# Two-stage normalize-and-convolve kernel: Y's first eviction before Y's statistics, and POOL makes one of Y's fp32 copies

### What does this kernel compute?

```python
# x: (4, 96, 128, 128) fp32; w1, w3, w5: (96, 1, k, k); w: (1, 1, 3, 3)
def gn(v):            # 32 groups of 3 channels
    g = v.reshape(B, 32, 3, H, W)
    m = mean(g, axis=(2, 3, 4)); s = var(g, axis=(2, 3, 4))
    return ((g - m) / sqrt(s + 1e-5)).reshape(v.shape)

h = gn(x)
x = x + alpha[0] * h + alpha[1] * dw1(h) + alpha[2] * dw3(h) + alpha[3] * dw5(h)   # stage X
x = x + conv3(gn(x)) + b                                                           # stage Y, same 3x3 for all channels
```

### Which lines change?

In 14 of the 16 units of Y (1 to 14) the fp32 copy of the last batch is computed by POOL instead of ACT, in a fifth tile slot. DVE evicts Y's channel 0 ahead of `y_stats` instead of behind it. ACT carries channel 0 over after Y's first batch instead of after its third. TensorE's mean product moves from step 1 of X's channel 0 to step 9, its variance product from step 7 of channel 0 to step 5 of channel 1 (a channel of X has 15 steps of four products).

```diff
-        gn_f = sb("gn_f", [P, 2 * NF, CG, 2, W])
+        gn_f = sb("gn_f", [P, 2 * NF + 1, CG, 2, W])
...
+        def by_pool(s, i, b):
+
+            return s == Y and 1 <= i < LAST and b == NB - 1
...
-                    conv(X, i, 0, None, i + 2 if i > 2 else None)
-                    conv(X, i, 1)
+                    conv(X, i, 0, None, i + 2 if i > 2 else None, 9, None)
+                    conv(X, i, 1, None, i + 2 if i > 2 else None, None, 5)
...
-                        if k >= NF:
+                        if k >= NF and not by_pool(s, i, b):
                             act.wait_ge(lo_done[s], k - NF + 1)
...
-                        nc.scalar.activation(gn_f[:, f_slot(s, i, b), :, :, :], src, ACT.Identity, **by)
+                        if not by_pool(s, i, b):
+                            nc.scalar.activation(gn_f[:, f_slot(s, i, b), :, :, :], src, ACT.Identity, **by)
...
-                    normalize(Y, j - 1, (0, 1, 2))
+                    normalize(Y, j - 1, (0,))
                     cross_over(y, 0)
-                    normalize(Y, j - 1, (3,))
+                    normalize(Y, j - 1, (1, 2, 3))
                     cross_over(y, 1)
...
+                        if by_pool(s, last, NB - 1):
+                            dve.wait_ge(f_last_done, last)
...
+                evacuate(Y, y, 0)
+                if i < NU:
                     y_stats(i)
-                evacuate(Y, y, 0)
...
                     k = NB * i + b
+                    if by_pool(s, i, b):
+                        n = q_of(s, i)
+                        pool.wait_ge(affine_ready, n + 1)
+                        pool.wait_ge(lo_done[s], k)
+                        nc.gpsimd.tensor_scalar(gn_f[:, f_slot(s, i, b), :, :, :], x_of(i)[:, b, :, :, :],
+                                                g_mul[:, n % 2, NB + b:NB + b + 1], g_add[:, n % 2, NB + b:NB + b + 1],
+                                                ALU.mult, ALU.add).then_inc(f_last_done, 1)
+                        pool.wait_ge(f_last_done, i)
                     pool.wait_ge(hi_done[s], k + 1)
```

More of the change, by code:

```diff
@@ L152, in preact_conv_stack @@
         lo_split_done = [sem(f"lo_split_done{s}") for s in "XY"]
+        f_last_done = sem("f_last_done")
         lo_done = [sem(f"lo_done{s}") for s in "XY"]
@@ L184, in f_slot @@
                 return (NF * s + b) % (2 * NF)
+            if by_pool(s, i, b):
+                return 2 * NF
             return NF * s + (NB * i + b) % NF
+        def by_pool(s, i, b):
+            return s == Y and 1 <= i < LAST and b == NB - 1
         def crossed(i, c):
```

### Where does the old version spend its time?

How to read it: one execution, slowest core, us unless ns; L and a number is a source line. 1 busy time by engine, 2 the same in 40 slices (tenths; PEclk the granted TensorE clock), 3 DMA queues, 4 the chain that set the end, 5 groups by cost and what they waited for, 6 DMA issues and landing times.

```text
span 417.9 us, 12579 instructions
## 1 busy us (share of the span) xinstructions
PE 316.2 (76%) x5206; PEld 271.2 (65%) x5206; DVE 318.4 (76%) x688; ACT 303.9 (73%) x372; POOL 261.9 (63%) x206
## 2 busy tenths in 40 slices
PE   2493777655979797779787798869897979896630
PEld 2362466544979776669676577667776879896420
DVE  7764889872898979688979597968887878599420
ACT  1317437099999998959998968987897989957220
POOL 6414335068788877766877666877586778856511
PEclk9997598985999999989999999998998999999675
DMA  7579596201786769777886779676976517702955
GB/s 154 159 195 222 140 215 148 75 2 47 168 202 165 194 173 231 182 194 201 209 210 178 198 189 210 172 214 176 230 191 187 165 50 209 197 19 61 271 148 151
DMA packets 113213, 70.01 MB, mean 168 GB/s; under 512 B 4732, under 2 KB 110084, under 8 KB 113156
## 3 DMA queue, kind: packets, MB, share of 16 engines
q1 hardware_dynamic: 106464, 65.90, 62.0%
q10 hardware_dynamic: 6692, 3.30, 3.1%
HBM read 41.10 MB, written 28.09 MB: 166 GB/s over the span
## 4 chain that ended last, share of the span: by engine, by line
SPq 31%; DVE 31%; DMA 15%; PE 9%; issue 5%; ACT 4%; ACTq 2%; POOLq 0%; POOL 0%; DVEq 0%
DVE xt L698 15%; DVE stats L642 11%; PE ps L378 8%; SPq L238 7%; SPq L264 6%; DMA edge_scratch<-gnX 4%; SPq L251 4%; DMA edge_scratch<-gnY 4%; DMA xt<-in_x_dram 3%; SPq L216 3%; SPq L304 3%; SPq L224 2%; SPq L221 2%; SPq L217 2%; DMA haloX<-edge_scratch 2%
## 5 line engine op out<-in xcount | busy, mean ns | idle before, releaser
L378 PE MATMUL ps<-gnX,band 64*64 64x512 f16 x2880 | 186.2, 406 | 40.4 <-DVE xt L698 28.9
L378 PEld LDWEIGHTS ps<-gnX,band 64*64 64x64 f16 x2880 | 161.2, 189 | 61.3 <-issue 53.9
L698 DVE SCALAR_TENSOR_TENSOR xt<-ps,unscale,xt 128x512 f32<-128x512 f32 (+1 forms) x194 | 143.6, 747 | 45.3 <-PE ps L378 42.9
L868 POOL TENSOR_TENSOR gnX<-gn_f,gnX 128x768 f16<-128x768 f32 x60 | 92.6, 1543 | 56.6 <-ACT gnX L553 56.6
L642 DVE BATCH_NORM_STATS2 stats<-xt 128x6 f32<-128x384 f32 x256 | 121.1, 546 | 8.7 <-DMA xt<-in_x_dram 8.1
L552 ACT ACTIVATE gn_f<-xt,g_add,g_mul 128x768 f32<-128x768 f32 x120 | 122.1, 1017 | 4.9 <-DVE g_add L682 4.3
L378 PE MATMUL ps<-gnY,band 64*64 64x512 f16 x1728 | 107.8, 391 | 5.9 <-DVE xt L698 5.9
L868 POOL TENSOR_TENSOR gnY<-gn_f,gnY 128x768 f16<-128x768 f32 x60 | 92.6, 1543 | 31.1 <-ACT gnY L553 31.1
L378 PEld LDWEIGHTS ps<-gnY,band 64*64 64x64 f16 x1728 | 92.7, 188 | 16.2 <-issue 8.5
L877 POOL TENSOR_TENSOR xt<-xt,cross 128x512 f32<-128x512 f32 x47 | 61.6, 1312 | 48.7 <-ACT cross L562 48.6
L562 ACT ACTIVATE cross<-ps,unscale 64x512 f32<-64x512 f32 x94 | 64.1, 682 | 29.1 <-PE ps L378 27.5
(11 more groups left out here) (78 smaller groups left out, 96.6 us busy)
## 6 DMA issues: line engine op xcount, KB each, us to landing
out_dram<-xt SPq DMA_DIRECT2D x56, 384.0 KB, 4.8
xt<-in_x_dram SPq DMA_DIRECT2D x48, 384.0 KB, 5.8
band<-diag_scratch SPq DMA_DIRECT2D x48, 160.0 KB, 2.9
haloX<-edge_scratch SPq DMA_DIRECT2D x32, 185.2 KB
xt<-in_x_dram SPq DMA_DIRECT2D x20, 192.0 KB, 4.1
xt<-in_x_dram ACTq DMA_DIRECT2D x12, 192.0 KB, 4.2
out_dram<-xt SPq DMA_DIRECT2D x12, 192.0 KB, 3.8
haloY<-edge_scratch SPq DMA_DIRECT2D x30, 55.5 KB
```

Of the source, the lines that this page charges most:

```text
L378: mm = nc.tensor.matmul(ps[to, c, half, :], weights(rows, half), moving(rows, half), start=first, stop=last)
L698: ev = nc.vector.scalar_tensor_tensor(out=here, in0=ps[frm, c, half, :].rearrange("h (b w) -> h b w", b=NB), scalar=unscale[rows, at:at + ...
L868: nc.gpsimd.tensor_tensor(gn_lo[s][:, i % 2, :, b, :, PAD:PAD + W].rearrange("p e c w -> p c e w"), gn_f[:, f_slot(s, i, b), :, :, :], gn_ ...
```

### How long did it take before?

| | |
|---|---|
| runs | 423.22 and 424.8 us, median 424.01 us |
| profiled execution, time / span | 419.74 / 417.9 us |
| busy PE, DVE, ACT, POOL | 76%, 76%, 73%, 63% |
| mean busy share of all 16 DMA engines by the main queue | 62.0% |
| chain that ended last: SP's queue, DVE, DMA, PE, ACT | 31%, 31%, 15%, 9%, 4% |
| L552 ACT, fp32 copy of one batch (128x768) | 1017 ns, x120 |
| L868 POOL, low part of one batch (128x768) | 1543 ns, x120 |
| L877 POOL, cross add of one channel (128x512) | 1312 ns, x47 |
| L562 ACT, half of one channel's `cross` | 682 ns, x94 |

### What did the forecast say?

Bounds taken: TensorE's wait for DVE at a period's end, SP's queue in mid-span. Gains of 0 to 0.3 us in ten or so middle periods and about 0.5 us in five or so others, some 3 to 4 of 424, gave 421 us (411 to 431).

### What happened to the run time?

Slower: a run takes 1.2% more time than it did.

The changed kernel takes 427.33 us (median of 11 runs, 422.68 to 429.73); the kernel before, with the runs that stood beside it, 422.05 us (median of 10). The ratio is 1.0123, with a 95% interval of 1.007 to 1.0176: slower by 1.2%, where 421 us had been forecast. The profiled execution's span grew from 417.9 to 426.6 us.

The account below looks back on a forecast made before the run.

Parts of the forecast that it names:

- TensorE's wait for DVE at X's start goes: At a period's end, evicting Y's channel 0 before Y's statistics removes TensorE's wait; X begins up to 2.3 us sooner.
- Most of it is taken back by later products, which leave ACT's next copies no earlier: After X's start, mean and variance products come about 3 us later, so ACT's next copies are no earlier than before.
- the periods in which SP's queue has slack: The five or so periods before and behind the ten middle ones: about 0.5 us gained in each.
- within 2%: Whole kernel's time within 2% of before: chance 0.60, against 0.22 for faster and 0.18 for slower by over 2%.
- ACT's crossing of channel 1 may hold X's second channel: In ACT's order, the crossing of channel 1 now stands behind three batches and may hold X's second channel; no size given.
- POOL's pass delays Y's low part, and SP sends Y's edges late: Strongest slower case: low part 2 to 3 us late, 14 periods each 0.8 us longer, 435 us; no chance of its own.
- In the middle of the span SP's queue takes what is left: In the ten or so middle periods, SP issues almost without a break and no faster; gain only 0 to 0.3 us each.
- TensorE would reach the halo products sooner than their rows came: TensorE reaches X's halo products sooner, though already waiting for haloX in seven of ten periods, 11.3 us in all.
- put too high at 1.5 us: POOL's 14 more passes, each about 1.5 us, judged by its subtraction of the same size.

### Why was the prediction wrong?

The forecast was 421 us, about 3 us better than before; measured was a kernel 1.2% slower (ratio 1.0123, interval 1.007 to 1.0176).

**The main cause: what the early eviction gains at X's start is lost in the chain that closes the loop.** A period ends when DVE has the scales of the next normalization (the affine step), since ACT can't normalize the next unit of X without them. That chain runs from Y's statistics on DVE through TensorE's mean product, its variance product and ACT's square root. With the eviction of Y's channel 0 ahead of the statistics, these begin later, and the mean product, which stood at step 1 of X's channel 0, is put at step 9; the variance product goes from step 7 of channel 0 to step 5 of channel 1. X did begin sooner, 13.67 us behind the affine step in the median period instead of 16.81 us, but the affine step now came 8.70 us behind X's start instead of 3.80 us. The sum is a median period of 22.37 us instead of 20.61 us, and over the 13 middle periods 286.8 instead of 277.9 us, which is the growth of the span. Of the 4.9 us, 2.2 are those by which the mean product begins later behind X's start (2.45 instead of 0.29 us); the other 2.7 are those by which the variance product follows the mean product later (4.2 us behind it instead of 1.5 us).

The evidence: on the kernel before, the early eviction with its late mean product and with the variance product right behind channel 0, and no other part of the change, alone took 1.0103 of the time (1.0055 to 1.0151), and the changed kernel with its variance product put there took 1.0102 (1.0053 to 1.0152). POOL's pass alone (the fp32 copy of one batch of Y) took 1.0024 (0.9975 to 1.0073). The two products in their late places alone, without the early eviction, took 1.0422 (1.0326 to 1.0518), in large part because TensorE's granted clock was low behind X's start in 10 of 13 periods (8.2 us or more to the affine step there, 6.6 us in the other three); in the changed kernel it was 1.00 in 12 of 13. The early eviction and the late mean product are one thing: with the products at their old steps TensorE would stand still until the statistics are through, and that wasn't tried.

**"TensorE's wait for DVE at X's start goes": right.** 19.2 us in ten periods fell to 1.0 us.

**"Most of it is taken back by later products, which leave ACT's next copies no earlier": right in kind, and the step that failed.** The mean and variance products were put at about 3 us later behind X's start, and that was taken to cancel a gain of up to 2.3 us. In the changed kernel the variance product, the later of the two, began 4.9 us later behind X's start (6.70 instead of 1.79 us), and the affine step with it (8.70 against 3.79 us): the delay is larger than the gain, not equal to it. The sum then went wrong by its own terms as well: it gave the periods in which SP's queue has slack a gain of 0.5 us each, though a gain of 2.3 us and a delay of 3 us leave a loss. The periods without a wait for transfers did lose: of the 13 middle ones the kernel before had four at full clock in which TensorE waited for no halo rows, and they went from 20.05, 20.09, 20.07 and 19.51 us to 20.75, 22.37, 22.38 and 20.55 us. That the whole change stayed within 2% was among what had been forecast as likeliest; its sign was not.

**"ACT's crossing of channel 1 may hold X's second channel": right, and left out of the sum.** A crossing is ACT's copy of half of a channel of Y's product out of PSUM, and X's channel may not begin before it. It did hold it: TensorE waited for it 13.2 us in eleven waits, 1.37 to 1.38 us in most, and the variance product stood behind that wait, where DVE waited for it 27.7 us in eleven waits. This is part of why 3 us became 4.9 us. ACT takes its instructions in the order of its program: it waited 19.5 us in all for TensorE's Y channel 0 ahead of its crossing, with three batches of Y and the crossing of channel 1 behind that wait. The Trainium skill, "PSUM — Partial Sum Buffer", section "Engine vs sequencer instructions", says that ScalarE's, VectorE's and GpSimdE's queues are strict FIFO; the trace agrees, as ACT stood still for 1.85 us in one such wait ahead of the crossing and took up its next batch only behind it.

In the changed kernel ACT's order set the period: in nine of eleven middle periods it was 20.52 to 20.54 us plus ACT's wait ahead of the crossing of channel 0 (22.37 us with 1.83, 24.56 with 4.03, 21.14 with 0.60). In all nine periods in which that wait was over 0.7 us, TensorE had waited 1.3 to 2.8 us for the halo rows of X, so late transfers came into the loop this way. Yet it isn't the cause by itself. With the crossings back in their places that wait was zero, and the kernel took 1.0299 of the time, though there the clock was low behind X's start in 9 of 13 periods; with the variance product right behind X's channel 0 as well, and the clock low in two, 1.0170; with the variance product alone moved, 1.0102. Each link moved showed the next: ACT's square root behind the crossing, POOL's low parts ahead of the next unit's, X's start behind the crossing.

**"POOL's pass delays Y's low part, and SP sends Y's edges late": the way to the other side that was named, and not the cause that came true.** Y's low part did come later, 20.6 instead of 18.4 us behind the affine step in the first full period, and SP waited 9.9 instead of 3.2 us for it. But the pass brings only part of that delay: alone on the kernel before it put the low part at 18.8 us and cost nothing that can be measured, and in the changed kernel without it the low part still came at 19.5 us, behind ACT's early crossing. That kernel took 1.0164 of the time, no less than with the pass.

**"In the middle of the span SP's queue takes what is left": right.** From 195 to 290 us the changed kernel's transfers were issued a nearly steady 3.2 to 4.4 us behind those of before; the loss was made ahead of that stretch and behind it. That TensorE would reach the halo products sooner than their rows came was right too: its wait for X's halo rows grew from 11.3 to 18.0 us.

What stays open: why the runs with more of the change taken back end at 1.010 to 1.017 rather than lower; their intervals overlap, and the difference between them isn't explained. What ACT's early crossing costs at an equal clock wasn't measured either.

### What carries over to other kernels?

A wait at the start of a stage is worth taking away only if the chain that closes the loop isn't lengthened by it: write a period as two stretches that add up (here scales ready to X's start, X's start to the next scales) and price both, since a gain in one can be paid in the other when both hang on the same engine's order. In this kernel it was better to leave work that waits for nothing (DVE's statistics) in front of work that waits for another engine (the eviction), and the early crossing brought ACT's wait for TensorE into the loop. And before two runs are compared, look at the granted clock of the stretch that differs: here it made up much of how slow two of them were.

### What was not expected of the hardware?

- POOL's scale-and-shift of one 128x768 fp32 batch took far less than its subtraction of the same size, 990 against 1545 ns, so it had been put too high at 1.5 us:

```profile
L887 POOL TENSOR_TENSOR gnY<-gn_f,gnY 128x768 f16<-128x768 f32 x60 | 92.7, 1545 | 62.1 <-ACT gnY L561 60.6
...
L882 POOL TENSOR_SCALAR gn_f<-xt,g_mul,g_add 128x768 f32<-128x768 f32 x14 | 13.9, 990 | 0.2 <-POOL gnY L887 0.2
```

  The page's groups of the changed kernel (count, busy us, mean ns, idle before). The Trainium skill, "GPSIMD Engine Reference", section "3.1 Elementwise — side-by-side cycle accounting", puts the two-input `tensor_tensor` at about 2.6 cycles an element and a tight unrolled loop at about 1.8 at best, which makes an estimated ratio of 1.44; here it is 1545 / 990 = 1.56.

- TensorE's clock made some affine steps later. With the two products late on the kernel before, X's first 36 products behind a 2.88 us wait took 2.25 us in one period and 3.87 us in another. In the longer one the mean granted clock from 170.0 to 174.5 us was 0.69, in the other, from 147.4 to 151.0 us, 1.00 (of the two levels, 1.2 and 2.4 GHz, the lower stood for part of the longer stretch). Windows of that run (start:end, length, busy us and instructions of TensorE, its weight loads, DVE, ACT and POOL, granted clock, DMA share, GB/s):

```profile
147.40:151.00 3.60, 3.52 (x66) 3.55 (x70) 1.51 (x6) 2.98 (x4) 2.94 (x3) 1.00 0.92 261
170.00:174.50 4.50, 4.50 (x65) 3.27 (x61) 1.05 (x5) 2.23 (x3) 3.12 (x3) 0.69 0.89 214
```

  The stretch from X's start to the affine step came to 6.64 us in the period at full clock and to 8.27 us in the other; in 10 of that run's 13 periods it was 8.2 us or more. It isn't peculiar to that run: in the kernel before, behind a wait of 2.3 us ahead of X, the clock fell in two periods (5.2 us to the affine step) and stayed in others (3.8 us). Which periods it takes can't be told from these traces.
